# Order of exponentials and copy-outs on ScalarE in the attention loop of a two-layer decoder

**Profiler page.** One profiled execution on the slowest core, in us unless ns is written; L12 is line 12 of the kernel. 1 busy time (PEld: TensorE's weight loads), 2 busy tenths in 40 slices (PEclk: granted clock), 3 DMA queues, 4 the chain that ended last, 5 costly groups with the idle time before them and its releaser, 6 DMA issues.

```text
span 4509.9 us, 47995 instructions
## 1 busy us (share of the span) xinstructions
PE 3857.7 (86%) x15752; PEld 2038.4 (45%) x15760; DVE 3081.9 (68%) x4131; ACT 2302.7 (51%) x4201; POOL 2285.2 (51%) x1206
## 2 busy tenths in 40 slices
PE   7879889789769995799999999999999987887786
PEld 3444444444459993233333333433333333444443
DVE  3566447446631112599999999999999998546646
ACT  4455455445622222666667666666666663332432
POOL 2354345334500003578888787778887785230220
PEclk9999999999979997899999999999999999788788
DMA  6000000000068883011111111111111120000000
GB/s 223 19 6 11 19 15 2 19 15 10 1 254 317 314 315 113 26 35 34 48 34 40 36 48 33 40 36 34 48 36 38 36 91 25 8 10 10 10 1 10
DMA packets 102383, 272.99 MB, mean 61 GB/s; under 512 B 9776, under 2 KB 55728, under 8 KB 96400
## 3 DMA queue, kind: packets, MB, share of 16 engines
q1 hardware_dynamic: 97216, 256.75, 16.5%
q0 software_dynamic: 4944, 13.51, 0.9%
HBM read 237.32 MB, written 32.90 MB: 60 GB/s over the span
## 4 chain that ended last, share of the span: by engine, by line
PE 37%; DVE 18%; POOL 18%; issue 16%; ACT 9%; SPq 1%; DMA 0%; POOLq 0%; another core or an unknown queue 0%; DVEq 0%; ACTq 0%
POOL AR L672 11%; DVE AR L1940 8%; PE PS L1450 8%; PE PS L1337 6%; DVE PS L1934 4%; PE PS L1393 4%; POOL AR L773 3%; PE PS L1347 3%; PE PS L1364 3%; PE PS L1169 3%; ACT AR L1035 2%; PE PS L1177 2%; PE PS L1196 2%; PE PS L1209 2%; PE PS L1443 1%
## 5 line engine op out<-in xcount | busy, mean ns | idle before, releaser
L773 POOL TENSOR_TENSOR AR<-AR 128x1024 f32<-128x1024 f32 x512 | 1217.6, 2384 | 414.8 <-DVE AR L1940 338.4
L1940 DVE TENSOR_TENSOR_SCAN AR<-AR,PS 128x1024 f32<-128x1024 f32 x512 | 1170.4, 2286 | 17.6
L672 POOL TENSOR_TENSOR AR<-AR,rden 128x1024 f32<-128x1024 f32 x320 | 606.2, 1895 | 1002.0 <-DVE rden L1671 935.1
L1450 PE MATMUL PS<-AR,ident 128*128 128x512 f32 x2048 | 1024.6, 628 | 33.4 <-POOL AR L773 33.3
L1035 ACT ACTIVATE AR<-AR,mcol 128x511 f32<-128x511 f32 x1024 | 668.1, 712 | 140.9 <-DVE AR L1940 138.6
L1934 DVE TENSOR_TENSOR PS<-AR,PS 128x1024 f32<-128x1024 f32 x512 | 627.9, 1226 | 79.0 <-PE PS L1435 60.0
L1450 PEld LDWEIGHTS PS<-AR,ident 128*128 128x128 f32 x2048 | 371.6, 194 | 481.1 <-issue 413.5
L1209 PE MATMUL PS<-ident,AR 128*128 128x128 f32 x2560 | 379.4, 295 | 107.0 <-POOL AR L672 92.1
L1209 PEld LDWEIGHTS PS<-ident,AR 128*128 128x128 f32 x2560 | 299.6, 150 | 354.0 <-POOL AR L672 221.8
L1196 PE MATMUL PS<-AR 32*128 32x512 f32 (+1 forms) x1280 | 318.3, 710 | 45.1 <-ACT e L830 11.7
L837 ACT ACTIVATE AR<-PS 128x512 f32<-128x512 f32 x320 | 189.7, 593 | 302.5 <-PE PS L1209 301.8
(11 more groups left out here) (259 smaller groups left out, 4682.5 us busy)
## 6 DMA issues: line engine op xcount, KB each, us to landing
AR<-in_xw SPq DMA_DIRECT2D x39, 3072.0 KB, 10.5
AR<-mid_cs SPq DMA_DIRECT2D x256, 256.0 KB, 3.3
mid_xs<-AR SPq DMA_DIRECT2D x32, 512.0 KB, 7.7
AR<-mid_xs SPq DMA_DIRECT2D x39, 128.0 KB, 9.6
mid_ys<-AR POOLq DMA_DIRECT2D x39, 128.0 KB, 7.9
AR<-in_ctx SPq DMA_DIRECT2D x8, 512.0 KB, 4.9
AR<-in_mask SPq DMA_DIRECT2D x4, 1024.0 KB, 5.4
mid_x<-AR SPq DMA_DIRECT2D x8, 512.0 KB, 3.0
```

The costliest lines, as they stand in the source:

```text
L672: pool.tensor_tensor(probs[:, i % 4], probs[:, i % 4], rden[:, i % 4, :].rearrange("p (q o) -> p q o", o=1).to_broadcast([P, 2, 512]), ALU ...
L773: pool.tensor_tensor(m_HC[:, W % 3], m_H[:, W % 3, :].rearrange("p (c s) -> p c s", c=2), m_cb[:, n % 4:n % 4 + 1, :].to_broadcast([P, 2, ...
L1450: ins = pe.matmul(PS[:, 2 * hf + c, :], ident[:], m_HC[:, W % 3, c, :], start=False, stop=n == NS - 1)
L1940: v.tensor_tensor_scan(m_H[:, W % 3, :], m_dA[:, W % 4].rearrange("p c s -> p (c s)"), PS[:, 4:6, :].rearrange("p c s -> p (c s)"), 0.0, A ...
```

**Starting point.**

| | before |
|---|---|
| median of 3 | 4508.8 us (4502.06 to 4511.59) |
| profiled execution | 4511.59 us, span 4509.9 us |
| PE busy | 3857.7 us, 86% |
| DVE busy | 3081.9 us, 68% |
| ACT busy | 2302.7 us, 51% |
| POOL busy | 2285.2 us, 51% |
| ACT copy-out L837, x320 | 189.7 us busy, 302.5 us idle before, released by PE L1209 |
| ACT exponentials L827, 384 from PSUM | 259.6 us busy, 95.5 us idle before |

**Computes.**

```python
# layer 0, 16 heads of 64, with one zero key
dots = jnp.einsum('bhnd,bhmd->bhnm', q, k) * SCALE
attn = jax.nn.softmax(dots, axis=-1)
out = jnp.einsum('bhnm,bhmd->bhnd', attn, v)
# layer 0, masked, 16 heads of 16
scores = jnp.where(m == 0, jnp.float32(-1000000000.0), scores)
p_attn = jax.nn.softmax(scores, axis=-1)
out = jnp.einsum('bhqk,bhkd->bhqd', p_attn, v)
# layer 1, 8 heads of 32
a = jax.nn.softmax(jnp.einsum('bhnd,bhmd->bhnm', qh, kh) / jnp.sqrt(jnp.float32(d)), axis=-1)
ca = jnp.einsum('bhnm,bhmd->bhnd', a, vh)
```

**Modification.** In the loop of ScalarE's attend, the exponentials of step i are now issued ahead of the copy-out of step i - 3, where they were issued behind it. This holds for AT_A and AT_E. In AT_B the copies sit in the lines above, in pairs at even steps, ahead of the exponentials as before.

```diff
                 for i in range(n + LAG):
                     if at == AT_B and i % 2 == 0:
                         for k in (i - LAG, i - LAG + 1):
                             if 0 <= k < n:
                                 copy(k)
+                    if i < n:
+                        exps(i)
                     if i >= LAG and at != AT_B:
                         copy(i - LAG)
-                    if i < n:
-                        exps(i)
```

**After the run.** The edit cost 1.1% of the run time.

The changed kernel takes 4557.54 us (median of 4, 4556.92 to 4558.54) against 4509.72 us of before beside it: a ratio of 1.0111, interval 1.0099 to 1.0124, so 47.8 us slower.

A forecast was written before the change was run, and what follows sets the result against it. The prediction took TensorE to set the pace where the change acts. Terms of 28 and 6 us in the first attention and 13 us in the last summed to 47 us, or 4556 us, range 4532 to 4590.

The forecast's parts named there:

- The path: First attention: TensorE runs without a gap at 3.09 us a step; its next transposes would wait for ScalarE's later copy-out.
- The stall's equation: First attention: stall S makes the step 3.09 + S and the scores-to-transposes distance 3.09 + 2S; S about 0.33 us.
- The first attention's term: First attention, steady part: some 21 steps in each of four batches lose about 0.33 us each, 28 us.
- The seven steps ahead of them: First attention, before the steady steps, where values are still missing: estimated 0.2 us each, 6 us.
- The last attention's term: Last attention at full clock: 2.65 us steps need about 3.5 us distance, S 0.42 us, about 30 steps, 13 us.
- The steps at a clock of 0.51: Last attention's other steps: at 3.9 us they are longer than the distance needed, so they lose nothing.
- the sum of 47 us: Whole kernel: the terms of the first and last attention together, giving 4556 us.
- the exponentials would start sooner and pull the loop forward: Rival, attention loop: earlier scores, maxima and copies keep the time at 4509 us; within 0.2% 0.05, faster 0.02.
- the pauses would lower TensorE's clock: TensorE: stalls might make the clock fall and cost more than 47 us; no size or chance given.
- ScalarE's load is the limit: Rival named with the experiments: ScalarE's work sets the step; four extra exponentials, old order, about 4530 us; no chance given.

**Why the prediction was right, and which of its terms were off.**

The main cause: ScalarE's copy-out of the transposed probabilities frees the bank of PSUM (the memory that TensorE writes its results to) that TensorE's next transposes write. Behind the exponentials it ends only 3.53 us after the scores (128.31, the scores at 124.78), and the transposes start 0.10 us later, while TensorE, which sets the pace, is ready for them 3.09 us after the scores. TensorE therefore stops 0.54 us at every other step of the first attention. Put between the two exponentials, the copy-out ended 0.24 us before TensorE needed it, and the kernel took 4514.2 us, against 4557.5 us with the copy-out last and 4510 us with it first.

**The path.** It was said that TensorE is without a gap in the first attention, and that ScalarE's copy-out, formerly early by more than a microsecond, would become what its next transposes wait for. Right: in the changed kernel the copy-out ends at 128.31 and the transposes start at 128.41, after an idle time of 0.54 us. The Trainium skill, page "PSUM — Partial Sum Buffer", section "Engine vs sequencer instructions", says that the queues of ScalarE, VectorE and GpSimd are strictly first in, first out. By that rule a copy-out whose data is ready stays behind an exponential that still waits, and the trace agrees: transposes that started at 124.74 took 1.06 us, and ScalarE, idle for 1.65 us until 126.29, took up their copy-out only at 127.72, behind the exponentials.

**The stall's equation.** It was said that the distance from the scores to the next transposes holds two stalls, so that an overrun costs half of itself a step, 0.33 us. The halving was right, the even spread was not: the stall comes as 0.54 us and none in turn, and the mean step grew by 0.29 us. The distance itself was put a little too long: 3.75 us were predicted from the end of the scores to the next transposes, and it was 3.63 us (124.78 to 128.41). The prediction let the copy-out begin at the end of the small exponential, 0.21 us after its start; in the changed kernel it began 0.09 us after it (127.63 and 127.72). With 0.37 us more of small exponentials ahead of the copy-out the stall grew by 0.37 us and the mean step by 0.18 us.

**The first attention's term.** 28 us for 21 steady steps in four batches were about 24 us (21 x 0.29 x 4). The seven steps ahead of them, estimated at 0.2 us each, were too small: in the second batch they took 22.6 us instead of 20.1, which is 0.36 us each. The first four of them grew from 2.86 to 3.11 us in the mean; the last three, 2.89 us before, took 3.39 us, as long as the steady steps. In the early steps TensorE had stopped in the kernel before too, here in the first batch for 0.73 us:

```profile
85.37 0.74 DVE L1696 TENSOR_SCALAR nm<-mx 128x2 f32<-128x2 f32 x1
86.02 0.68 DVE L1660 COPY AR<-PS 128x512 f32<-128x512 f32 x1
...
86.84 1.06 PE L1209 MATMUL PS<-ident,AR 128*128 128x128 f32 x8 [0.73 <-DVE AR L1660]
```

There it waited for VectorE's copy of the other bank (L1660), which stood behind VectorE's tiny negation of the maximum. In the changed kernel it stops in the second batch for 0.89 to 1.07 us, and ScalarE's copy-out ends the wait:

```profile
397.51 1.89 POOL L672 TENSOR_TENSOR AR<-AR,rden 128x1024 f32<-128x1024 f32 x1 [1.43 <-DVE rden L1671]
...
398.80 0.63 DVE L1696 TENSOR_SCALAR nm<-mx 128x2 f32<-128x2 f32 x1
399.46 0.69 ACT L827 ACTIVATE AR<-PS,nm 128x512 f32<-128x512 f32 x1 [1.17 <-DVE nm L1696]
...
400.89 0.59 ACT L837 ACTIVATE AR<-PS 128x512 f32<-128x512 f32 x1
401.58 1.07 PE L1209 MATMUL PS<-ident,AR 128*128 128x128 f32 x8 [1.07 <-ACT AR L837]
```

The negation takes 0.17 us in the steady steps and longer in these, in both kernels: in the second batch 0.63, 0.74, 0.74 and 0.74 us before and 0.63 us four times after. The exponentials wait for it, but since it is not longer than before, it does not explain the growth; the 0.2 us a step had no working behind it.

The last step of each batch, which was left out of the sum, added 0.8 us, some 3 us in four batches, and a further 2.6 us lie outside the first attention's own steps. In all, the two layer-0 attentions took 40.5 us more where 34 were predicted; with the new order in the first attention alone the kernel took 4549.97 us, 39.9 us more than before.

**The last attention's term.** 13 us were predicted. The mechanism is the same, with a step of 3.38 us and one of 2.65 us in turn at full clock, a mean loss of 0.37 us where 0.42 were said. From the first to the last transposes of its four calls the last attention took 195.8 us instead of 184.2: 11.6 us more, so the term was nearly right. With the changed order and four more small exponentials a step in the first attention, the last attention's calls took 198.7 us. The steps at a clock of 0.51 lost nothing, as predicted: TensorE is busy for all of 18 us there, before and after. Part of the difference from 13 us lies in when the clock rises: in two of the four calls the step in which it rose took 3.7 and 3.6 us instead of 4.9, in one it was 4.9 instead of 3.7.

Up to the end of the span only 8.1 us of the 11.6 are left, since the code between and behind the calls, which the change does not touch, took 416.2 us instead of 419.7. That is a variation from one execution to another: it took 416.3 us in the order of before with four more small exponentials, and 419.7 us in the changed order with the same four. The times give 7.6 us, as the difference of the changed kernel to the one with the new order in the first attention alone, with an uncertainty of several microseconds. So the sum of 47 us rests on the right mechanism, but that it came within 1 us of the measured 47.8 us is luck: one term was too large by 4 us, one too small by 4 us, one a little too large, and some 6 us were missing.

**The rivals.** That the exponentials would start sooner and pull the loop forward did not happen; they start when the maximum is there, and ScalarE's idle time ahead of them rose from 95.5 to 315.6 us. That the pauses would lower TensorE's clock did not happen either: it is 1.00 in the steady steps of the first attention before and after, and with the new order there alone the last attention and all behind it took the 607.0 us of before. That ScalarE's load is the limit is refuted by a pair: four small exponentials more a step cost 28 us in the changed order and nothing (4511.2 us) in the order of before.

**What to carry to other kernels.**

On an engine that works in order, look at who waits for each instruction, not at how busy the engine is: an engine at 51% cost 48 us here, since the copy that frees the bottleneck's buffer stood behind work that waits for the bottleneck's newest output. Put what releases the bottleneck first; or measure the distance from the newest input to the release and keep it under the bottleneck's own step, as the copy between the two exponentials did. Where the bottleneck's loop links two stages, an overrun is shared by two steps and costs half of itself a step.

**What the runs showed of the hardware that was not expected.**

A VectorE operation on 128x2 elements took 0.63 us instead of 0.17 us while GpSimd's 1.89 us multiplication ran, and ended at 399.43, 0.03 us after it (399.40). The Trainium skill, page "SBUF — State Buffer", section "Who interferes with whom", says that only the SBUF port pair shared by VectorE and GpSimd causes contention, and that it is an exclusive lock; the trace agrees in that VectorE's operation ended with GpSimd's, but no run here separates this cause from another.

Small ScalarE operations shown as 0.2 us each cost only about 0.1 us when they follow one another: four of them put the next one back by 0.37 us (152.23 to 152.60).

The profiled execution of before held one wait of 9.91 us on ScalarE, ahead of a PSUM copy-out (L939) at the start of layer 1, that the trace calls "remote". The four experiments each held one of 9.9 to 10.3 us at the same line, the changed kernel none. So this wait is a likely part of the 9.7 us by which that stretch was shorter in the changed kernel's trace, and it has nothing to do with the order of the copy-outs in the attentions, since the kernels with the new order in the first attention had it too. What it was stays open:

```profile
1765.97 0.60 ACT L939 ACTIVATE AR<-PS 128x512 f32<-128x512 f32 x1 [9.91 <-remote]
```
